# Gates and experts of two layers: gates prepared within the attention, expert outputs turned

## The diff under test

The stages of gates, and of statistics behind layers 1 and 2, are no longer stages of their own. The gates of a chunk (layer 1) or of a batch of 8 tiles (layer 2) are worked out on VectorE between the steps of the attention, with its max and match_replace in place of the loop over maxima; TensorE turns them, ScalarE keeps them, and they are stored to DRAM. Expert weights are loaded during the attention; in layer 2 GpSimd scales w2 by mult there. In the experts the second product has the weights as the fixed operand and 512 tokens as the moving one, so the output is turned and all units of a chunk and the bias sum up in one bank. The gates, read back from DRAM for every partition, are multiplied into the hidden values by GpSimd ahead of that product (not for the shared units, which come first). The finished chunk is turned back and added to x, and VectorE takes its statistics there. `l1_experts` has the form of `l2_experts` without the linear half.

```diff
+class Statistics:
...
+    def take(self, v, k):
+        for t in range(CH):
+            ins = v.bn_stats(self.six[:, k * CH + t, :], self.of[:, k * CH + t, :])
...
+    def aggregate(self, v, k):
+        v.wait_ge(self.taken, k + 1)
+        for t in range(CH):
+            ins = v.bn_aggr(self.mv[:, k * CH + t, :], self.six[:, k * CH + t, :])
...
+                m1.load(sp, d, experts_loaded)
+                for k in range(NC):
+                    sp.wait_ge(gates_kept.sem, gates_kept.at(k))
+                    sp.dma_start(pr.gates_dram[0:NE, k * CW:(k + 1) * CW], m1.gt[0:NE, k * CW:(k + 1) * CW])\
+                        .then_inc(m1.stored, 16)
+                    if k == 0:
+                        sp.wait_ge(m1.stored, 16)
+                        sp.dma_start(m1.gb0[:], pr.gates_dram[0:NE, 0:CW].unsqueeze(0).broadcast_to([P, NE, CW]))\
+                            .then_inc(m1.spread0, 16)
+                sp.wait_ge(experts_loaded, 64)
...
+                def shift_logits(k, u, j):
+                    c = Chain(v, shift_steps)
+                    c.base = k * SHIFT_STEPS
+                    hold(v, pr.gate_v, r_taken.sem, r_taken.at(k))
+                    c.link(v.tensor_tensor(lg[:, u], pr.logits[:, ds(k * CH, CH), 0:NE],
+                                           brow[:].unsqueeze(1).broadcast_to([P, CH, NE]), ALU.add))
+                    v.sem_inc(pr.gate_v, 1)
+                    c.link(v.reduce_max(gm[:], lg[:, u], AX))
+                    v.sem_inc(pr.gate_v, 1)
+                    v.tensor_tensor(lg[:, u], lg[:, u], bc(gm[:], NE), ALU.subtract).then_inc(gate_shifted.sem, 1)
...
+                def choose(k, u, j):
+                    c = Chain(v, choose_steps)
+                    c.base = k * CHOOSE_STEPS
+                    hold(v, pr.gate_v, gate_exped.sem, gate_exped.at(k))
+                    c.link(v.reduce_sum(gsum[:], gp[:, u], AX))
+                    v.sem_inc(pr.gate_v, 1)
+                    c.link(v.reciprocal(grec[:], gsum[:]))
+                    v.sem_inc(pr.gate_v, 1)
+                    c.link(v.tensor_tensor(gp[:, u], gp[:, u], bc(grec[:], NE), ALU.mult))
+                    v.sem_inc(pr.gate_v, 1)
+                    for t in range(CH):
+                        c.step(v.max(best[:, t], gp[:, u, t]))
+                    c.wait()
+                    v.sem_inc(pr.gate_v, 1)
+                    c.link(v.memset(best[:, :, 1:8], -1.0))
+                    v.sem_inc(pr.gate_v, 1)
+                    for t in range(CH):
+                        c.step(v.match_replace(left[:, u, t], best[:, t], gp[:, u, t], 0.0))
+                    c.wait()
+                    hold(v, pr.gate_v, gates_turned.sem, gates_turned.at(k - 2))
+                    v.tensor_tensor(gs[:, u, :, 0:NE], gp[:, u], left[:, u], ALU.subtract).then_inc(gates_ready.sem, 1)
+                lagged(v, (0, norm), (1, highest), (2, finish), (0, keep_keys), (1, shift_logits), (2, choose))
...
+                def keep_gates(k, u, j):
+                    hold(act, pr.gate_a, gates_turned.sem, gates_turned.at(k))
+                    nc.scalar.activation(m1.gt[:, ds(k * CW, CW)], q_ps[0:ROWS], ACT.Copy).then_inc(gates_kept.sem, 1)
...
+                lagged(act, (1, exps), (3, keep_gates), (2, exp_gates), (2, keep_outputs), (0, project))
...
+                def turn_gates(k, u, j):
+                    pe.wait_ge(r_taken.sem, r_taken.at(min(k + 2, NC - 1) if isinstance(k, int) else k + 2))
+                    pe.wait_ge(gates_kept.sem, gates_kept.at(k - 1))
+                    pe.wait_ge(gates_ready.sem, gates_ready.at(k))
+                    for t in range(CH):
+                        mm = pe.transpose(q_ps[0:ROWS, t * P:(t + 1) * P], gs[:, u, t], pr.idf[:])
+                    mm.then_inc(gates_turned.sem, 1)
...
+                lagged(pe, (1, scores), (3, turn_gates), (2, sum_values), (0, turn), (2, outputs), (0, project))
...
+                        if t == 3:
+                            shift_logits(b, c)
+                        elif t == 4:
+                            soften(b, c)
+                        elif t == 5:
+                            find(c)
+                        elif t == 6:
+                            strike(c)
+                        elif t == 7:
+                            weigh(b, c)
...
+                def turn_gates(b):
+                    pe.wait_ge(gates_ready, b + 1)
+                    for t in range(TPB):
+                        mm = pe.transpose(pr.ps[0:ROWS, 4 + t // CH, t % CH * P:(t % CH + 1) * P], gs[:, t], pr.idf[:])
+                    mm.then_inc(gates_turned, 1)
...
+def l2_experts(pr):
...
+                sp.wait_ge(m2.stored, B * 16)
+                for k in range(1, NC):
+                    if k >= 2:
+                        sp.wait_ge(gated, (k - 1) * NR)
+                    sp.dma_start(gb[k % 2][:], pr.gates_dram[0:NR, k * CW:(k + 1) * CW].unsqueeze(0)
+                                 .broadcast_to([P, NR, CW])).then_inc(spread[k % 2], 16)
...
+                    pool.wait_ge(hid_ready, n + 1)
+                    if n >= HID:
+                        pool.wait_ge(y_part, n - HID + 1)
+                    pool.tensor_tensor(hidg[:, n % HID], hid[:, n % HID], gb[k % 2][:, n % NE - NS], ALU.mult)\
+                        .then_inc(gated, 1)
...
+                def gate_linear(n):
+                    v.wait_ge(gelu_done, n + 1)
+                    if n >= HID:
+                        if routed(n - HID):
+                            v.wait_ge(gated, routed_to(n - HID))
+                        if not routed(n):
+                            v.wait_ge(y_part, n - HID + 1)
+                    out = hid if routed(n) else hidg
+                    v.scalar_tensor_tensor(out=out[:, n % HID], in0=h_ps(n), scalar=b1[:, n % NE, 0:1],
+                                           in1=gel[:, n % 2], op0=ALU.add, op1=ALU.mult).then_inc(hid_ready, 1)
...
+                for n in range(UNITS):
+                    gate_linear(n)
+                    if n > NE:
+                        if n % NE == 6:
+                            add(n // NE - 1)
+                        elif n % NE == 8:
+                            take(n // NE - 1)
+                        elif n % NE == 10:
+                            st.aggregate(v, n // NE - 1)
+                add(NC - 1)
+                take(NC - 1)
+                st.aggregate(v, NC - 1)
+                st.finish(v, twice=True)
...
+                def second(n):
+                    k = n // NE
+                    if routed(n):
+                        pe.wait_ge(gated, routed_to(n))
+                    else:
+                        pe.wait_ge(hid_ready, n + 1)
+                    if n % NE == 0 and k >= 2:
+                        pe.wait_ge(y_kept, k - 1)
+                    pe.matmul(y_ps(k), w2[:, n % NE], hidg[:, n % HID], start=n % NE == 0, stop=False)\
+                        .then_inc(y_part, 1)
+                def sum_biases(k):
+                    pe.matmul(y_ps(k), b2[:], gt[:, k * CW:(k + 1) * CW], start=False, stop=True).then_inc(y_sum, 1)
...
+                first(0)
+                first(1)
+                for n in range(UNITS):
+                    if n + 2 < UNITS:
+                        first(n + 2)
+                    second(n)
+                    if n % NE == NE - 1:
+                        sum_biases(n // NE)
+                    if n % NE == 4 and n > NE:
+                        turn_back(n // NE - 1)
+                turn_back(NC - 1)
...
-        l1_attention(pr)
-        pr.end()
-        top_gates(pr, 8, 1, False, "l1_bg")
-        pr.end()
-        experts(pr, "m1", 8, 128, False, 9)
-        pr.end()
-        statistics(pr)
-        pr.end()
-        l2_attention(pr)
-        pr.end()
-        top_gates(pr, 15, 3, True)
-        pr.end()
-        experts(pr, "m2", 17, 128, True)
-        pr.end()
+        with ExitStack() as layer:
+            pr.m1 = ExpertWeights(pr, layer, "m1", 8, 1, 9)
+            l1_attention(pr)
+            pr.end()
+            l1_experts(pr)
+            pr.end()
+        with ExitStack() as layer:
+            pr.m2 = ExpertWeights(pr, layer, "m2", 17, 2, 17)
+            l2_attention(pr)
+            pr.end()
+            l2_experts(pr)
+            pr.end()
         with ExitStack() as layer:
             pr.x1 = pr.sb(layer, "x1", [P, NT, D])
-            pr.rstd2 = pr.sb(layer, "rstd2", [P, NT])
-            statistics(pr, twice=True)
-            pr.end()
```

More of the change, by code:

```diff
@@ new lines, with __init__, load @@
+class ExpertWeights:
+    def __init__(self, pr, ctx, name, ne, units, rows):
+        self.name = name
+        self.w1 = pr.sb(ctx, name + "_w1", [P, ne, units * P])
+        self.b1 = pr.sb(ctx, name + "_b1", [P, ne, units])
+        self.w2 = pr.sb(ctx, name + "_w2", [P, ne, D])
+        self.b2 = pr.sb(ctx, name + "_b2", [rows, D])
+        self.gt = pr.sb(ctx, name + "_gates_turned", [rows, T])
```

(271 more changed lines are left out.)

276 lines of the change are left out of this document (131 added, 145 removed).

## The computation

```python
xn = layernorm(x)
x = x + L1_attn(xn) + L1_ffn(xn)      # window attention; 8 experts, the best one taken
xn = layernorm(x)
x = x + L2_attn(xn) + L2_ffn(xn)      # causal attention; 15 experts, best 3 taken, and a shared one
# L1_ffn
probs = softmax(xn @ Wg + bg)
h = gelu(einsum('nd,edh->neh', xn, W1) + b1)
eo = einsum('neh,ehd->ned', h, W2) + b2
out = probs.max() * eo[argmax(probs)]
# L2_ffn
topk_w = topk_w / (sum(topk_w) + 1e-20)          # of softmax(xn @ gate_w.T), 3 of 15
a = gelu(g) * xh * geglu_mult                    # xh, g: the halves of xn @ fc1_w + fc1_b
y = einsum('etd,te->td', a @ fc2_w + fc2_b, comb) + shared(xn)
```

## The kernel as it stood

| what | us |
|---|---|
| median of 3 runs | 2992.17 (2983.07 to 2998.7) |
| the profiled execution: time / span | 2986.31 / 2984.6 |
| TensorE busy | 2374.0 (80%) |
| VectorE busy | 1951.8 (65%) |
| ScalarE busy | 999.9 (34%) |
| GpSimd busy | 1173.8 (39%) |
| granted TensorE clock, mean | 0.905 |

### One profiled run, no edit

The page is one execution under the profiler, slowest core; times in us unless marked ns, Lnnn a source line. Parts: engine busy times, 40 slices in busy tenths (PEclk is TensorE's granted clock), DMA queues, the critical chain, the costliest instruction groups (busy, mean ns, idle before and its releaser), DMA issues. The chain is left out here.

```text
span 2984.6 us, 57175 instructions
## 1 busy us (share of the span) xinstructions
PE 2374.0 (80%) x16697; PEld 1450.9 (49%) x16697; DVE 1951.8 (65%) x4943; ACT 999.9 (34%) x1746; POOL 1173.8 (39%) x1710
## 2 busy tenths in 40 slices
PE   3585999999999962869688858999947769999656
PEld 2352444444444422647466644666634447777435
DVE  5896666766667646435566664666658868888551
ACT  2321444444444430324222222222212225555322
POOL 3555888888888840000111100000005434444331
PEclk9796999999999985979799988999978769999879
DMA  2240111111111126000000000000002224444430
GB/s 67 67 114 27 44 45 45 43 43 42 45 45 43 41 62 157 1 15 0 23 1 0 0 12 34 0 0 0 1 12 69 66 91 152 149 151 150 124 96 28
DMA packets 101829, 157.10 MB, mean 53 GB/s; under 512 B 13527, under 2 KB 41230, under 8 KB 101230
## 3 DMA queue, kind: packets, MB, share of 16 engines
q1 hardware_dynamic: 95126, 145.30, 15.4%
q10 hardware_dynamic: 6624, 10.82, 1.3%
HBM read 99.59 MB, written 56.49 MB: 52 GB/s over the span
## 5 line engine op out<-in xcount | busy, mean ns | idle before, releaser
L720 POOL TENSOR_SCALAR one_hot<-places,slot 128x256 bf16<-128x256 f32 x512 | 461.6, 925 | 13.4 <-POOL slot L717 13.4
L808 DVE CUSTOM_DVE_ANT_0 masked_scores<-banks,band_mask 128x384 bf16<-128x384 f32 (+1 forms) x512 | 253.7, 523 | 195.7 <-PE banks L915 150.4
L1452 DVE SCALAR_TENSOR_TENSOR sums<-banks,gates_chunk,sums 128x128 f32<-128x128 f32 x800 | 224.0, 342 | 77.5 <-PE banks L1525 77.4
L1417 POOL TENSOR_TENSOR x<-x,sums 128x512 f32 x16 | 20.3, 1268 | 627.4 <-DVE sums L1452 627.4
L1513 PE MATMUL banks<-xn_turned,w 128*128 (+1 forms) x400 | 209.7, 607 | 63.7 <-DVE w L1426 42.7
L1525 PEld LDWEIGHTS banks<-w,hidden 128*128 128x128 f32 x1600 | 207.7, 192 | 91.2 <-issue 80.2
L1525 PE MATMUL banks<-w,hidden 128*128 128x128 f32 x1600 | 214.3, 277 | 5.7 <-DVE hidden L1435 4.3
L1435 DVE SCALAR_TENSOR_TENSOR hidden<-banks,b,gelu 128x512 f32<-128x512 f32 x136 | 102.0, 750 | 131.0 <-ACT gelu L1491 131.0
L2725 ACT ACTIVATE p_windowed<-banks 128x512 f32<-128x512 f32 (+1 forms) x256 | 146.0, 571 | 100.1 <-PE banks L2795 83.0
L972 PE MATMUL banks<-p_local,v_banded 128*32 128x384 f32 (+2 forms) x1280 | 177.1, 406 | 0.0
L1491 ACT ACTIVATE gelu<-banks,b 128x512 f32<-128x512 f32 x136 | 93.3, 686 | 218.7 <-PE banks L1515 216.3
(11 more groups left out here) (411 smaller groups left out, 5436.1 us busy)
## 6 DMA issues: line engine op xcount, KB each, us to landing
head_sums<-sums SPq DMA_DIRECT2D x128, 256.0 KB, 2.0
q_stack<-q_parts SPq DMA_DIRECT2D x128, 144.0 KB
k_stack<-k_parts SPq DMA_DIRECT2D x128, 144.0 KB
value_sums<-head_sums SPq DMA_DIRECT2D x40, 256.0 KB, 4.4
inverses<-inverse_denominators ACTq DMA_DIRECT2D x40, 256.0 KB
q_linear<-q_parts SPq DMA_DIRECT2D x64, 144.0 KB
k_linear<-k_parts SPq DMA_DIRECT2D x64, 144.0 KB
gates_by_unit<-turned_gates SPq DMA_DIRECT2D x32, 256.0 KB
```

The costliest lines, as they stand in the source:

```text
L720: ins = pool.tensor_scalar(hot[u][:, t], places[:], slot8[:, t:t + 1], None, ALU.is_equal)
L808: v.tensor_tensor_reduce(out=seen[:, t, lo:hi], in0=query_ps(G_LOC[t])[:, lo:hi], in1=mask[:, lo:hi], scale=1.0, scalar=LOW, op0=ALU.add, ...
L1452: ins = v.scalar_tensor_tensor(out=acc[:, u, t], in0=pr.ps[:, 4 + n % 2, t * D:(t + 1) * D], scalar=gc[:, u, t, e:e + 1], in1=acc[:, u, t] ...
```

## A guess before measuring

The prediction took TensorE to bound both expert stages. Removing 96 us of stages, weight loads and stalls, less 40 us added to the attentions, saves 56 us: 2936 us, range 2904 to 2966.

## On the chip

New time over old: 0.977, so faster.

The changed kernel takes 2922.64 us (median of 4, 2920.36 to 2925.65) against 2992.14 us: a ratio of 0.977, 95% interval 0.9742 to 0.9798, so 69.5 us less. The profiled execution took 2925.65 us, its span is 2923.9 us.

A forecast was written before the change was run, and what follows sets the result against it.

The forecast's parts named there:

- TensorE bounds the experts, so the idle stages ahead and behind count in full: Both expert stages: TensorE is the limit, so gates and statistics of both layers, 76 us, come off the path.
- VectorE's relief in the experts is worth little by itself: Expert stages: the work leaving VectorE, 244.86 us busy in layer 2's, was mostly hidden behind TensorE.
- stalls between chunks: Expert stages: fewer stalls between chunks may give 8 us in all.
- the new form asks the same of TensorE: Expert stages: four products of 128 columns become one of 512; a bias product and four transposes stand in on either side.
- GpSimd's new multiplications: Expert stages: GpSimd's multiplications should be hidden behind TensorE.
- The removed terms: Both layers: 76 us of stages plus 28 of weight loads, less 16 kept, plus 8 of stalls, 96 us removed.
- The load of weights: Head of each expert stage: the load comes off the path, about 28 us for both layers.
- the tails: Each expert stage keeps about 8 us: its start, and a tail turning back, adding and measuring the last chunk.
- Layer 1's attention grows by 30 us: Layer 1's attention: gate steps and new transposes add 3.2 us a chunk, 26 us, plus 4 us at the ends.
- The place of the steps: Layer 1's attention: 16 chained VectorE steps of about 0.17 us put some 2.7 us ahead of the next chunk.
- Layer 2's attention grows by 10 us: Layer 2's attention: gate work in its four longer batches costs 10 us, an estimate.
- The total: Whole kernel: 96 us removed less 40 us added in the attentions, 56 us saved, giving 2936 us.

## Looking back

### Why the prediction was right in sign and size, and where its terms missed

The main cause of the outcome is that layer 2 lost stages in which TensorE stood still: its gates, experts and statistics fell from 439.3 to 372.4 us, and 53 of these 66.9 us are time ahead of TensorE's first product and behind its last. Its attention took back 3.9 us. With layer 2 alone in the new form the kernel took 0.9776 of its time before (2924.3 against 2986.24 us); with the whole change 0.977. For the gates, a run that shortened their stage alone shows that such time counts in full; for the statistics and the load of weights it is read from the stages, as no run puts either back by itself.

- *TensorE bounds the experts, so the idle stages ahead and behind count in full: right.* The prediction held that TensorE sets the experts' pace, so that what stands before and after its products is path. In layer 2 of the kernel before, TensorE stood still for 40.5 us ahead of the experts' first product, for gates (26.6 us) and the load and scaling of weights (13.9 us), and for 18.5 us behind its last product. After the change the first product of the experts starts with the stage, and 6.3 us remain at the end. With the loop over maxima taken out of the old gates stage, that stage fell from 26.6 to 12.0 us and the kernel by at least as much (ratio 0.9924).
- *VectorE's relief in the experts is worth little by itself: right.* VectorE's sums of expert outputs left it with the change, and the prediction took them for hidden. With three quarters of its sums left out of the old stage, a unit still took 2.6 us and the kernel only 9 us less. The turned form did shorten the stretch from the first to the last product, from 380.4 to 366.5 us in layer 2 and from 133.4 to 126.7 in layer 1: 20.6 us, where the prediction put 8 us for stalls between chunks. Most of it isn't stalls: TensorE's busy time fell by 9.8 us in layer 2's experts (375.3 to 365.5, of which the second products 145.0 to 138.8) and by 4.4 us in layer 1's (131.3 to 126.9), where the prediction said that the new form asks the same of TensorE. GpSimd's new multiplications were hidden: TensorE waited 1.2 us for them in layer 2.
- *The removed terms were about right.* Forecast 96 us, measured 38.5 + 66.9 = 105.4 us. The load of weights was put too high (28 us, a stage's length less TensorE's busy time, which also holds waits between products; TensorE's idle head was 6.3 and 13.9 us), the tails as well (8 us each; 5.2 and 6.3 us), and the shorter stretch made up for it.
- *Layer 1's attention grows by 30 us: the mechanism right, the size missed.* It grew by 43.1 us (110.3 to 153.4), more than the 38.5 us that layer 1's other stages saved. The prediction had 26 us in the chunks and 4 at the ends; measured were 25.7 us in the five chunks of the loop's steady part alone, for which it had 16, and 17.4 us ahead of them and behind them, for which it had 14. Two terms of a chunk were too small. A step was priced by its 0.17 us, but steps that wait for the one before start 0.33 us apart (the four maxima and the four replacements follow closer), so sixteen took 3.7 us a chunk and not 2.7. And the clock was left out: behind TensorE's waits (1.4 us for gates, 2.1 to 2.7 us for probabilities) the granted clock stood at 0.52 to 0.54, its lower level of 1.2 GHz, and sixteen products took 3.5 to 3.7 us instead of 2.05, which is some 7.7 of the 25.7 us (an estimate from the products' own times). A chunk came to 17 us instead of 11.9, where the forecast added 3.2 to a chunk that it put at about 11. At the ends, the first product started 7.0 us into the stage instead of 3.7, as VectorE waited 5.0 us for the bias of the gates ahead of the first normalization, which it had done during the loads before. In the drain TensorE stood 4.9 and 4.1 us waiting for the gates of the last two chunks. At the second of these waits it had nothing else to run; at the first, the last chunk's probabilities had been ready since 1318.74 us, but their turning stood behind the gates' in TensorE's order and started only at 1327.08.
- *The place of the steps was taken as given: this is what a reader should correct.* The prediction put them ahead of the next chunk, as this kernel has them, and priced that. With the same steps in the place where VectorE waited 5.1 us for TensorE, the attention took 118.5 us instead of 153.4 and the kernel 2888.42 us. With two steps left of sixteen it took 118.4 us, so in the gap the others cost next to nothing; the 8 us above the old 110.3 remain with either. The page "PSUM — Partial Sum Buffer" of the Trainium skill says, in "Engine vs sequencer instructions", that VectorE's queue is strictly first in, first out. The trace agrees: the normalization of the next chunk starts 0.56 us behind the last gate step, though its inputs, x and its mean, were there before the attention began.
- *Layer 2's attention grows by 10 us: too high, 3.9 us.* (With the new attention that stage took 296.4 to 299.1 us in the runs, with the old one 293.3 and 295.9.) There the steps are spread over five tiles of a batch. That this is why they stayed nearly free was not tried.
- *The total.* 96 less 40 was forecast, 105.4 less 47.0 measured: 58.4 us by stages. The median moved 69.5 us; the profiled execution before was 6 us faster than its median and the one after 3 us slower than its own. So the total holds two errors that nearly cancel, an undersized cost (40 for 47.0) and an undersized gain (96 for 105.4); that the stages' sum came within 3 us of the 56 us forecast is in part luck.

What stays open: whether layer 1's part gains a little. With layer 1 alone in the new form the kernel took 0.9973 of its time (0.9961 to 0.9986), its own stages 279.5 us against 280.8.

### What to carry to other kernels

Here a stage in which the engine that bounds the kernel stood still was worth its full length (14.7 us off the gates stage came off the kernel in full); look for those before thinking about busy shares. When its work is moved into a neighbouring stage, its price is set by where it stands in the engine's program order: put it right ahead of a wait that is there anyway (here the addition to x, ahead of which VectorE idled 3.5 us in the kernel before and 5.1 us in the changed one), and not ahead of what the bounding engine needs next. Price chained small operations from the start of one to the start of the next, not by their durations.

### What the runs showed of the hardware

The clock did not always fall behind the same wait. In the changed kernel five chunks had their products at 3.47 to 3.68 us behind waits of 2.12 to 2.66 us; with layer 1 alone changed, the same five waits were followed by 2.02, 2.05, 2.79, 2.78 and 2.05 us. The page "TensorE: Matmul & The Clock Gate" of the Trainium skill calls the number of slow matmuls at a kernel's start run-variable ("What's actually happening"). These rows show such a spread in the middle of a kernel, between two executions of the same stage. The five groups of products differ by 6.2 us in sum, and the stage by 5.8 us.
